# A graph attention block on one core: row scores by one transpose, shifts on GpSimd, the mask evacuated by VectorE

## What was changed

Five things are changed together. The scores s1 by row come from one transpose of a 128 x 72 tile that VectorE keeps (s1 and, in its last eight columns, the maxima of s2), not from four products; the largest s2 is spread by one product with broadcast operands. GpSimd makes the shifts, in two more small operations. VectorE evacuates the mask in all graphs (in graph 0, ScalarE still takes the second half). `exps` has three activations and not two, and the copy `hsum_rep` is gone. Graph 0 has a new order: 26 products ahead of the first transpose, half of the first normalisation on VectorE, `node_values` ahead of `scores_on_all`, and GpSimd makes three tiles of head 0.

```diff
-    POOL_FIRST = [0, 3] + [3, 2] * (H // 2 - 1)
+    POOL_FIRST = [3, 3] + [3, 2] * (H // 2 - 1)
...
 gpsimd
-            def inverse_roots(half, done):
-                pool.tensor_tensor(rs[:, half, :], var[:, half, :], minus_half[:, :], ALU.pow).then_inc(done, 1)
+            def inverse_roots(n, half, roots, negated, done):
+                pool.tensor_tensor(rs[:, half, :], var[:, half, :], minus_half[:, :], ALU.pow).then_inc(roots, 1)
+                pool.wait_ge(roots, n + 1)
+                pool.tensor_scalar(nrs[:, half, :], rs[:, half, :], -1.0, None, ALU.mult).then_inc(negated, 1)
+                pool.wait_ge(negated, n + 1)
+                pool.tensor_tensor(shift[:, half, :], mv[:, half, :, 0], nrs[:, half, :], ALU.mult).then_inc(done, 1)
...
 tensor
             pe.wait_ge(consts, CONSTS)
+            for _ in range(WARM):
+                nc.tensor.matmul(acc_flat[1][:, 0:P], ident[:, :], ident[:, :], start=True, stop=True)
...
-            def scores_by_row(n, ps):
-                if not is_zero(n):
-                    pe.wait_ge(hT_done, n + 1)
-                for c in range(N // BANK):
-                    last = nc.tensor.matmul(ps[0:H, c * BANK:(c + 1) * BANK], w_s[:, 0:H], hT[:, c * BANK:(c + 1) * BANK],
-                                            start=True, stop=True)
-                last.then_inc(sT_ps, 1)
...
+            def score_rows(n):
+                pe.wait_ge(s1_kept, n + 1)
+                pe.wait_ge(tmax_done, n + 1)
+                settle(pe)
+                nc.tensor.transpose(rows_ps[0:H * T + H, :], s1n[:, :], ident[:, :]).then_inc(sT_ps, 1)
...
             scores(0)
+            score_rows(0)
+            largest(0)
+            pe.wait_ge(expo_step, 2)
+            pe.wait_ge(sT_done, 1)
+            node_values(0, 0, T // 2)
+            node_values(0, T // 2, T)
             scores_on_all(0)
-            maxima_by_row(0, fps[:, BANK:])
-            scores_by_row(0, acc_flat[1])
-            largest(0, fps[:, BANK:])
-            node_values(0, 0, T // 2)
-            pe.wait_ge(m_done, 1)
-            node_values(0, T // 2, T)
             mask_transpose(0, 0)
-            pe.wait_ge(sT_done, 1)
-            scores_on_all(1)
             mask_transpose(0, 1)
...
 scalar
-                nc.scalar.activation(sT[:, :], ps[0:H, :], ACT.Copy).then_inc(sT_done, 1)
+                nc.scalar.activation(sT[:, :], rows_ps[0:H * T, :], ACT.Copy).then_inc(sT_done, 1)
...
-                nc.scalar.activation(factor[p], expo[:, 0:2, :, :], ACT.Exp).then_inc(exp_done, 1)
-                nc.scalar.activation(rho[p][:, :, :], expo[:, 2, :, :], ACT.Exp).then_inc(exp_done, 1)
+                for c in range(2):
+                    nc.scalar.activation(factor[p][:, c, :, :], expo[:, 0, :, :], ACT.Exp,
+                                         scale=SLOPE if c else 1.0).then_inc(exp_done, 1)
+                nc.scalar.activation(rho[p][:, :, :], expo[:, 1, :, :], ACT.Exp).then_inc(exp_done, 1)
...
                     if front and h == 0:
-                        step = lambda: (h_out(b + 1), h_rep(b + 1))
-                    if front and h == 1:
-                        step = lambda: (rows_out(b + 1, fps), mask_out(b + 1, 1 - p, 0) if post else None)
-                    if front and post and h == 2:
-                        step = lambda: mask_out(b + 1, 1 - p, 1)
+                        step = lambda: h_out(b + 1)
+                    if front and h == 3:
+                        step = lambda: rows_out(b + 1)
+                        at = 4
...
 vector
-            def shifts(n, half, roots, done):
-                dve.wait_ge(roots, n + 1)
-                v.scalar_tensor_tensor(shift[:, half, :], mv[:, half, :, 0], -1.0, rs[:, half, :], ALU.mult,
-                                       ALU.mult).then_inc(done, 1)
+            def unit_in_rest():
+                dve.wait_ge(ln_shift, 1)
+                for t in range(R, T):
+                    v.tensor_scalar(xn[:, t, :], x_ln[:, t, :], rs[:, 0, t:t + 1], shift[:, 0, t:t + 1], ALU.mult,
+                                    ALU.add).then_inc(ln_rest, 1)
+            def mask_out(n, p, k):
+                dve.wait_ge(mask_ps, n * K + k + 1)
+                settle(dve)
+                v.tensor_scalar(mask[p][:, k * R:(k + 1) * R, :].rearrange("p r w -> p (r w)"), mps_flat,
+                                float(2 ** PACK_SHIFT), None, ALU.mult).then_inc(mask_done, 1)
...
-            def max_diagonal(n):
-                dve.wait_ge(smax_done, n + 1)
-                v.tensor_scalar(smax_diag[:, :], ident[0:H, 0:H], smax[:, 0:1], None, ALU.mult).then_inc(diag_done, 1)
...
-                v.tensor_copy(m_bc[:, :], ps[:, 0:H]).then_inc(m_done, 1)
...
-                v.tensor_scalar(expo[:, 1, :, :], expo[:, 0, :, :], SLOPE, None, ALU.mult).then_inc(expo_step, 1)
...
+                    if front and h - 1 in mask_heads(b):
+                        mask_out(b + 1, 1 - p, mask_heads(b).index(h - 1))
```

More of the change, by code:

```diff
@@ L48, in gat_block @@
     PACK_SHIFT = 5
-    CONSTS = 10
+    CONSTS = 9
     LAST_ORDER = [1, 0]
+    WARM = 26
     RHO_CAP = 100.0
@@ L113, in gat_block @@
         w_s = sb("w_s", [P, 2 * H], F32)
-        w_rep = sb("w_rep", [P, 2, P], F32)
+        w_rep = sb("w_rep", [P, 1, P], F32)
         edge = sb("edge", [P, H], F32)
@@ L124, in gat_block @@
         rs = sb("rs", [P, 2, T], F32)
+        nrs = sb("nrs", [P, 2, T], F32)
         shift = sb("shift", [P, 2, T], F32)
@@ L128, in gat_block @@
         hsum = sb("hsum", [P, 1], F32)
-        hsum_rep = sb("hsum_rep", [P, P], F32)
-        sn = sb("sn", [P, T, 2 * H], F32)
+        s1n = sb("s1n", [P, H * T + H], F32)
+        s2n = sb("s2n", [P, T, H], F32)
         thr = [sb(f"thr{p}", [P, T, H], F32) for p in range(2)]
@@ L133, in gat_block @@
         wsum = [sb(f"wsum{p}", [P, H, V], F32) for p in range(2)]
[L134 to L139, removed]
+        sT = sb("sT", [H * T, P], F32)
+        smax = sb("smax", [H * T + H, 1], F32)
+        expo = sb("expo", [P, 2, T, H], F32)
         rho = [sb(f"rho{p}", [P, T, H], F32) for p in range(2)]
@@ L159, in gat_block @@
         fps = pb("fps", [P, 2 * BANK], F32)
+        rows_ps = fps[:, BANK:BANK + P]
+        top = slice(H * T, H * T + H)
+        s1_cols = s1n[:, 0:H * T].rearrange("p (h t) -> p t h", h=H)
         acc_flat = [a[:, :, :].rearrange("p t c -> p (t c)") for a in acc]
@@ L196, in gat_block @@
         p_roots = sem("p_roots")
+        p_neg = sem("p_neg")
+        ln_neg = sem("ln_neg")
         p_shift = sem("p_shift")
         ln_done = sem("ln_done")
+        ln_rest = sem("ln_rest")
         hT_ps = sem("hT_ps")
         hT_done = sem("hT_done")
-        hrep_done = sem("hrep_done")
         s_ps = sem("s_ps")
@@ L323, in load_x_res @@
                 sp.dma_start(tiles(x_res[:, :, :]), nodes(graph(x, n))).then_inc(x_res_ld, 16)
+            scores_out(0, 0)
+            sp.wait_ge(ln_rest, T - R)
             load_x_ln(2, 1)
-            scores_out(0, 0)
             for t_, v in ((gam, gamma), (bet, beta)):
@@ L363, in _ @@
             for b in range(R):
-                pool.wait_ge(consts, 6 + b)
+                pool.wait_ge(consts, 5 + b)
                 pool.affine_select(out=pack[:, :], in_=pack[:, :], compare_op=ALU.not_equal, fill=float(2 ** PACK_BITS[b]),
@@ L385, in gen @@
                                        ALU.mult, ALU.add).then_inc(gen_pool, 1)
-            pool.wait_ge(const_ld, 3 * 16)
+            pool.wait_ge(x_ln_ld, 16)
             load_adj(0)
@@ L391, in _ @@
                 pool.wait_ge(ln_var, n + 1)
-                inverse_roots(n, ln_roots)
+                inverse_roots(n, n, ln_roots, ln_neg, ln_shift)
+            gen(0, 0, 0)
             gen(0, 0, 1)
@@ L408, in batch @@
                         pool.wait_ge(p_var, b)
-                        inverse_roots(1, p_roots)
+                        inverse_roots(b - 1, 1, p_roots, p_neg, p_shift)
                     if h == 3 and ahead:
                         pool.wait_ge(ln_var, b + 3)
-                        inverse_roots(0, ln_roots)
+                        inverse_roots(b + 2, 0, ln_roots, ln_neg, ln_shift)
             for b in range(Bn):
@@ L416, in _ @@
             pool.wait_ge(p_var, Bn)
-            inverse_roots(1, p_roots)
+            inverse_roots(Bn - 1, 1, p_roots, p_neg, p_shift)
         @block.tensor
@@ L445, in h_transpose @@
                 for t in range(T):
+                    if is_zero(n) and t == R:
+                        pe.wait_ge(ln_rest, T - R)
                     last = nc.tensor.transpose(fps[:, t * P:(t + 1) * P], xn[:, t, :], ident[:, :])
                 last.then_inc(hT_ps, 1)
-            def scores_by_row(n, ps):
-                if not is_zero(n):
-                    pe.wait_ge(hT_done, n + 1)
-                for c in range(N // BANK):
-                    last = nc.tensor.matmul(ps[0:H, c * BANK:(c + 1) * BANK], w_s[:, 0:H], hT[:, c * BANK:(c + 1) * BANK],
```

(103 more changed lines are left out.)

25 lines of the change are left out of this document (7 added, 18 removed).

## What the kernel has to compute

```python
h = maximum(layernorm(x), 0)                     # (8, 1024, 128)
Wh = (h @ W).reshape(8, 1024, 8, 16)
s1 = einsum('bnhd,d->bnh', Wh, a1); s2 = einsum('bnhd,d->bnh', Wh, a2)
e = s1[:, :, None, :] + s2[:, None, :, :] + edge_emb[adj]
e = where(e > 0, e, 0.2 * e)
e = where(adj == 0, -1e9, e)
alpha = softmax(e, axis=2)
o = einsum('bijh,bjhd->bihd', alpha, Wh).reshape(8, 1024, 128)
out = x + elu(layernorm(o) * gamma + beta)
```

## Where the time went without the edit

| what | before |
| --- | --- |
| median of three runs | 517.01 us (516.24 to 517.91) |
| the profiled execution's own time | 515.93 us |
| its span in the profile | 514.1 us |
| TensorE busy | 414.8 us, 81% |
| VectorE busy | 462.1 us, 90% |
| ScalarE busy | 455.3 us, 89% |
| GpSimd busy | 416.9 us, 81% |
| mean granted TensorE clock | 0.922 of full speed |
| chain that ended last | ScalarE 26%, GpSimd 24%, issue 23%, VectorE 13%, TensorE 12% |

### Its profile

One profiled execution on the slowest core, in us unless ns is written; L12 is line 12 of the kernel. 1 busy time (PEld: TensorE's weight loads), 2 busy tenths in 40 slices (PEclk: granted clock), 3 DMA queues, 4 the chain that ended last, 5 costly groups with the idle time before them and its releaser, 6 DMA issues.

```text
span 514.1 us, 15609 instructions
## 1 busy us (share of the span) xinstructions
PE 414.8 (81%) x6544; PEld 387.4 (75%) x6544; DVE 462.1 (90%) x736; ACT 455.3 (89%) x548; POOL 416.9 (81%) x200
## 2 busy tenths in 40 slices
PE   0869999799798798797979979897987997768930
PEld 0547999598687698587978979696976997768930
DVE  4177899899999999998999989999999999997796
ACT  3499999999999999998999989999999999995302
POOL 3129999999878799979999789989999899999401
PEclk9987999889989999997999879989999898997975
DMA  6654939287215913286033933169022422110021
GB/s 116 95 233 123 211 115 166 77 201 134 91 53 178 168 54 124 85 200 133 11 115 125 200 91 125 43 210 156 10 84 85 167 83 84 45 39 1 3 84 41
DMA packets 14387, 56.00 MB, mean 109 GB/s; under 512 B 1584, under 2 KB 1968, under 8 KB 10224
## 3 DMA queue, kind: packets, MB, share of 16 engines
q1 hardware_dynamic: 12144, 46.62, 24.8%
q0 software_dynamic: 2176, 8.39, 16.5%
HBM read 75.71 MB, written 4.46 MB: 156 GB/s over the span
## 4 chain that ended last, share of the span: by engine, by line
ACT 26%; POOL 24%; issue 23%; DVE 13%; PE 12%; DMA 1%; POOLq 0%; DVEq 0%; SPq 0%; ACTq 0%
POOL g L384 22%; ACT g L601 21%; PE mps L524 4%; PE acc L503 4%; DVE g L727 3%; DVE sumg L731 2%; ACT xn L637 2%; ACT mask L621 1%; POOL rs L372 1%; PE fps L471 1%; ACT hT L606 1%; DVE stats L756 1%; DVE summ L746 1%; DMA a<-in_L_gnn_a_dram 1%; ACT sT L616 1%
## 5 line engine op out<-in xcount | busy, mean ns | idle before, releaser
L384 POOL TENSOR_SCALAR g<-s1bc,bigs 128x1024 uint8<-128x1024 f32 x161 | 355.4, 2207 | 42.3 <-DMA s1bc<-s_rows 20.7
L601 ACT ACTIVATE g<-s1bc,bigs 128x1024 fp8e4<-128x1024 f32 x335 | 352.3, 1133 | 0.0
L503 PE MATMUL acc<-xp,g 128*128 128x102 bf16 x4096 | 213.5, 214 | 21.3 <-issue 9.6
L503 PEld LDWEIGHTS acc<-xp,g 128*128 128x128 fp8e4 x4096 | 206.8, 100 | 25.8 <-issue 24.9
L727 DVE TENSOR_TENSOR g<-g,mask 128x2048 uint32<-128x2048 uint32 x64 | 148.4, 2319 | 9.2 <-ACT g L601 5.3
L524 PE MATMUL mps<-xp,mask 128*128 128x136 bf16 x1536 | 125.2, 245 | 31.7 <-DVE summ L746 31.6
L524 PEld LDWEIGHTS mps<-xp,mask 128*128 128x128 fp8e4 x1536 | 120.1, 103 | 33.5 <-issue 33.3
L372 POOL TENSOR_TENSOR rs<-var,minus_half 128x8 f32<-128x8 f32 x16 | 53.4, 3337 | 39.9 <-DVE var L888 31.0
L731 DVE TENSOR_REDUCE sumg<-acc 128x272 f32<-128x816 f32 x64 | 63.7, 996 | 0.0
L645 ACT ACTIVATE agg<-agg,shift,rs 128x128 f32<-128x128 f32 x60 | 23.9, 480 | 27.1 <-DVE shift L766 27.1
L437 PEld LDWEIGHTS mps<-pack,adj 128*128 128x128 fp8e4 x512 | 14.2, 97 | 14.8 <-issue 14.8
(11 more groups left out here) (77 smaller groups left out, 330.5 us busy)
## 6 DMA issues: line engine op xcount, KB each, us to landing
s1bc<-s_rows SPq DMA_DIRECT2D x32, 1024.0 KB, 6.1
adj<-in_adj_dram POOLq DMA_DIRECT2D x8, 1024.0 KB, 15.3
x_res<-in_x_dram SPq DMA_DIRECT2D x9, 512.0 KB, 3.9
x_ln<-in_x_dram SPq DMA_DIRECT2D x7, 512.0 KB, 5.6
out_dram<-x_res SPq DMA_DIRECT2D x7, 512.0 KB, 2.8
out_dram<-x_res SPq DMA_DIRECT2D x2, 256.0 KB, 2.0
s_rows<-sT SPq DMA_DIRECT2D x8, 32.0 KB
w_sb<-in_L_gnn_W_dram SPq DMA_DIRECT2D x1, 64.0 KB, 4.0
```

What stands on the lines that cost most here:

```text
L384: pool.tensor_scalar(gu8[:, h % NG, j, :], s1bc[:, h, :], BIG, bigs2[p][:, j, h:h + 1], ALU.mult, ALU.add).then_inc(gen_pool, 1)
L503: last = nc.tensor.matmul(acc[h % 2][:, t, 0:CP].rearrange("p (a c) -> p a c", a=PARTS), g8[:, h % NG, j, t * P:(t + 1) * P], xp16[p][:, j ...
L601: nc.scalar.activation(g8[:, h % NG, j, :], s1, ACT.Relu, bias=bigs2[p][:, j, h:h + 1], scale=BIG, saturate=False).then_inc(gen_act, 1)
```

## A guess before measuring

VectorE and ScalarE were taken to bound the kernel together, with middle graphs unchanged; 517 less 4 us at the first head and 2.5 us in graph 0 gave about 510 us, with a range of 503 to 518 us.

## Measured

Run time went up by 3.0%.

The changed kernel takes 532.63 us (median of 4 runs, 530.34 to 533.05) against 517.07 us: 1.030 times the time of before, with a 95% interval of 1.028 to 1.032. The profiled execution's span is 531.2 us against 514.1 us.

A forecast was written before the change was run, and what follows sets the result against it.

The forecast's parts named there:

- The price of the mask on VectorE: Per graph, VectorE gains two evictions from PSUM; a same-size operation reading PSUM takes 1.21 us, so 2.4 us was put.
- The step that failed: Middle graphs: expected to stay as they are, within half a microsecond each.
- VectorE's own term: Per graph, VectorE loses about 1.95 us and gains 2.4 us, so it stands at about +0.4 us.
- The gain at the start: Start: values come some 6 us sooner, 4 us of it counted at the first head; 2 to 3 us more in graph 0.
- the second gain: Graph 0: ScalarE, relieved of three tiles and a mask, gives 2 to 3 us more before VectorE is full.
- the two limits: Middle stretch of 60 us: VectorE busy 58.8 us and ScalarE 58.1 us; only shortening both shortens a middle graph.
- The way to the other side: Mask's second half waits for VectorE, TensorE about 4 us later; 1.5 us reaching VectorE in seven graphs gives about 520 us.

## Afterwards

### Why the prediction was wrong

The kernel was forecast at 510 us and takes 532.63 us. Step by step:

**The price of the mask on VectorE was right.** It was put at 1.21 us for one eviction, by another operation that reads as much PSUM, and 1.211 us was measured. ScalarE, which did the same eviction in 1.00 us, was the faster engine for it. The Trainium skill says in "VectorE: DVE Perf Modes", section "Why PSUM operands drop a tier", that a PSUM operand keeps an fp32 operation at the slowest of VectorE's rates. No run here shows it, because none does the same operation from SBUF.

**The step that failed: "I expect the middle graphs to stay as they are, within half a microsecond each."** Six middle graphs grew from 58.36 to 61.03 us each, 16.1 us of the 17.1 us by which the span grew. The step added up busy times, put VectorE at 0.4 us more per graph, and took it that a ScalarE with less to do is never late. ScalarE did get 25.8 us less to do, and stood 51.0 us in front of one new place in its program: the copy of the row scores. Their transpose comes from TensorE behind the second half of the mask, the scores, head 2 and a mask product, and the mask's second half waits until VectorE has emptied the first. VectorE's own term was too small as well: where ScalarE's wait is gone but the mask stays on VectorE, VectorE is busy 1.0 us more per middle graph than in the kernel before (291.9 us in five graphs and not 287.0), and such a graph takes 0.9 us more. Its masking of g, which the sum left as it was, took 97.6 us of these five graphs and not 91.8; why it became slower is not shown.

**The main cause is the mask's evacuation by VectorE: 18.1 us.** With it alone put back on ScalarE the changed kernel takes 514.5 us and not 532.6. The 18.1 us have two parts.

- About 10 us are ScalarE's wait in front of the copy. With the copy of the row scores moved one head later on ScalarE, and the mask still on VectorE, the kernel takes 522.0 us; with TensorE's transpose moved ahead of one mask product instead, 521.9 us. Neither takes work from an engine. In five middle graphs VectorE stood idle 21.6 us in the changed kernel, 14.3 us of it for ScalarE's tiles of g, and 9.2 us with the later copy. With the mask on ScalarE the same later copy is worth only 1.0 us (514.5 to 513.5 us): without the mask's move the wait is 17.2 us and costs next to nothing.
- 8.4 us are the mask's move itself. In the kernel before, with nothing else changed, it raises the time from 516.9 to 525.2 us; in the changed kernel with the later copy, from 513.5 to 522.0 us. The traces put this down to VectorE's load. In the kernel before, VectorE was busy 287.0 of the 296.4 us of five middle graphs; with the mask moved there alone, 296.6 of 303.1 us. With the later copy it was busy 279.3 of 295.5 us without the mask and 291.9 of 301.1 us with it. Both times VectorE stood idle less with the mask than without it, so all of the growth is time in which it worked; TensorE's wait for the mask (27.8 and 38.6 us in the whole kernel) did not show as idle VectorE. This is read from traces, and no run isolates it: with only the second half on VectorE the kernel took 520.1 us, and TensorE's wait had moved to the next mask product, 28.3 us in all.

Against them stand the other parts of the change, the transpose, the shifts on GpSimd and the new start: together they gain 2.3 us (514.5 against 516.9 us). In the profiled executions the scores of graph 1 came 3.1 us sooner with them, and the six middle graphs together took 1.7 us longer. 18.1 - 2.3 = 15.8 us, and the measured difference is 15.6 us; the sum is made of the same runs and tests nothing by itself.

**The gain at the start was too high.** The values were to come some 6 us sooner, 4 us of which were counted up to the first head, and 2.5 us more in graph 0. The values came 4.7 us sooner (28.89 to 24.21 us), the first head 2.6 us (39.44 to 36.89 us), and at the scores of graph 1 the lead was 2.3 us; the second gain was not there.

**The middle graph without the mask's move did not shorten either.** The prediction held VectorE and ScalarE to be the two limits. With the mask on ScalarE and the later copy, VectorE did 9.1 us less than in the kernel before (462.1 to 453.0) and ScalarE 12.8 us less (455.3 to 442.5), and a middle graph still took 58.42 us against 58.36. Much of what ScalarE lost lies outside the middle: in five middle graphs it was busy 285.6 of 295.5 us (290.1 of 296.4 before), VectorE 279.3 and GpSimd 274.5 us (265.8 before). Which of the three holds the middle graph there was not isolated.

**The way to the other side was seen, and priced too low.** The prediction's strongest way to a slower kernel was this one: TensorE's scores, head 2 and mask products stand behind the eviction of the first half, about 4 us later. The trace has six waits of 3.6 to 6.7 us in the middle graphs, 34.3 us in all. It was given 1.5 us per graph, as the part that would reach VectorE, and the middle graphs grew by 2.7 us each, VectorE's load among it; the wait reached ScalarE first, by an instruction that the change itself had put behind that chain, and then VectorE, which waited 17.3 us for ScalarE's tiles of g and not 5.3. The Trainium skill says in "PSUM — Partial Sum Buffer", section "Engine vs sequencer instructions", that the queues of ScalarE, VectorE and GpSimd are strictly first in, first out; the trace agrees, with 7.15 us of idle ScalarE in one graph although two tiles of g behind the copy were free to be made.

### What to carry to other kernels

When work moves between engines, follow each moved instruction's result forward through every in-order program up to the first engine that stands still; a sum of busy times says nothing about that. A small copy that must wait belongs as late in its engine's program as its readers allow: 0.27 us of work cost about 10 us where it stood, and they came back when it was moved one head later. Test an evacuation's move and a reordering apart before they are put together: here the one costs 8.4 us alone, the other gains 2.3 us alone, and together they lose 15.6 us.

### What the runs showed of the hardware that was not expected

What came behind TensorE's wait for the mask ran at a lower clock. These are stretches of one middle graph of the changed kernel, in which TensorE waited 3.62 us for VectorE to empty the first half of the mask (length; PE, PEld, DVE, ACT, POOL busy; granted clock, DMA share, GB/s): TensorE at work, standing, and three times at work again.

```profile
219.90:224.00 4.10, 4.02 (x101) 3.86 (x98) 4.00 (x3) 4.10 (x5) 3.58 (x2) 1.00 0.51 132
224.00:227.50 3.50, 0.00 (x0) 0.00 (x0) 3.50 (x4) 3.50 (x4) 3.37 (x2) 0.84 0.00 0
...
228.40:232.30 3.90, 3.90 (x24) 3.90 (x21) 3.36 (x19) 3.90 (x5) 0.99 (x2) 0.50 0.55 40
232.30:237.30 5.00, 5.00 (x67) 4.94 (x66) 4.97 (x8) 1.70 (x2) 4.71 (x4) 0.57 1.03 107
237.30:241.00 3.70, 3.70 (x54) 3.69 (x51) 3.30 (x19) 0.00 (x0) 2.02 (x3) 1.00 0.92 95
```

TensorE had the full clock of 2.4 GHz before the wait (granted clock 1.00) and the lower level, 1.2 GHz, right after it (0.50), and had the full clock again in the stretch from 237.3 us (1.00). In between, the scores took 3.57 us (1.94 us in a middle graph of the kernel before, at a granted clock of 1.00) and head 2 took 5.09 us (3.25 us there): 3.5 us more on the way to the transpose, as much again as the wait itself. In all six graphs with such a wait the scores took 3.57 us; with the mask back on ScalarE, in five middle graphs where TensorE waited at most 0.2 us for it, they took 1.94 us. Over the whole kernel the scores' products took 26.3 us and not 18.0; with the mask back on ScalarE they took 16.3 us.
